# Layer norm factor passed from layer 1 to layer 2, row scaling on POOL, layer 1's sum on PE

### What does this kernel compute?

```python
x = _layernorm(x + L0(x, src, dst, W, gamma, beta))          # message sum, relu, inner layer norm
x = _layernorm(x + L1(x, W, attn_w, src, dst))               # attention: softmax over each receiver's edges
x = _layernorm(x + L2(x, src, dst, gamma, beta, W_self, W_neigh, b))
x = _layernorm(x + L3(x, edge_index, edge_type, 100000, ...))  # message sum, GRU cell

# L1: out = segment_sum(alpha[:, None] * (h @ W)[src], dst)
# L2: hn = layernorm(h) * gamma + beta
#     out = hn @ W_self + (segment_sum(hn[src], dst) / max(deg, 1)) @ W_neigh + b
```

### What was edited?

- L1: the weights of the slots are brought into columns by PE before the layer begins; POOL multiplies the sender rows in `S` by them in place, tile by tile; PE transposes the scaled rows; DVE scans them straight from PSUM. The DVE product with a broadcast weight row, and the 512 KB transfer that brought that row, are gone.
- L1: the own rows are added by PE (a product with the identity into the same PSUM banks) and not by DVE.
- L1: beside the norm's own scale it works out the factor of the next layer norm, sd / sqrt(var + eps (var + eps)), stores it as a third extra column of each row, and keeps it for the slot's own rows in `lastc`.
- L2: no statistics are taken of sender rows and own rows; POOL multiplies the sender rows by (stored factor) times (reciprocal degree) in place, and the own rows by `lastc`. The means need no subtraction, as the weights are centred.

```diff
-        DF = D + 2
+        DF = D + 3
...
-        ph["L1"] = phase(T // W, "ts wt sc y " + LN2, "ldx ldm lda sto")
+        ph["L1"] = phase(T // W, "wt ts sc y bn2 ag2 arg:2 sqj rcj nmj fd shj apa", "ldx ldm sto")
...
-        ph["L2"] = phase(T // W, "bn3 ag3 vq sq3 r3 wq wt ts sc " + LN1 + " u tr ev y " + LN2, "ldx ldm sto")
+        ph["L2"] = phase(T // W, "wt ts sc u tr ev y " + LN2, "ldx ldm sto")
...
-                    if take is not None:
-                        if q.old(g, 2):
-                            sp.wait_ge(*q.done("wt", g - 2))
-                            hold()
-                        sp.dma_start(flat(ring(A_, r % 2)), spread(take, g, W)).then_inc(rg["lda"][r], 16)
...
+                    if name == "L1":
+                        sp.wait_ge(*q.done("shj", g))
+                        hold()
...
-            SPQ.told(sp, "rk")
+            send(tkq, seq(take1_d))
...
+            def scale(out_, source, weights):
+
+                return g_.tensor_tensor(out_, source, weights.unsqueeze(2).to_broadcast([P, W, D]), ALU.mult)
+
+            def scale_tile(q, weights):
+                def f(g, r):
+                    rows = tiles(S, g, W)[:, :, 0:D]
+                    scale(rows, rows, tiles(weights, g, W)).then_inc(st["wt"], 1)
+                return f
+
+            q1, q2 = ph["L1"], ph["L2"]
+            pool.wait_ge(*V.at("rdeg"))
+            unrolled(q1.steps, [(0, scale_tile(q1, mx))])
             finish(pool, "L1")
+            hold()
             straight("G2", homei, tab12)
+
+            def scale_own(g, r):
+                pool.wait_ge(*q2.moved("ldx", g, r))
+                hold()
+                if q2.old(g, 2):
+                    pool.wait_ge(*q2.done("tr", g - 2))
+                    hold()
+                scale(ring(A_, r % 2), ring(X_, r), tiles(lastc, g, W)).then_inc(st["u"], 1)
+            pool.wait_ge(*V.at("msgs"))
+            unrolled(q2.steps, [(0, scale_tile(q2, rdeg)), (0, scale_own)])
             finish(pool, "L2")
...
+                if g == 0:
+                    v.memset(OW[:, :, :, D + 1:D + 2], 1.0)
+                v.tensor_tensor(OW[:, r, :, D:DF:2].rearrange("p t k -> p k t"), rsj[:, k, 1:4:2, :],
                                 sdj[:, k, 4:5, :].to_broadcast([P, 2, W]), ALU.mult).then_inc(st["fd"], 1)
...
+            dve.wait_ge(*PEQ.at("rdeg"))
+            do(v.tensor_copy(mx[:, :], PS[:, 7, 0:T]))
+            step(v.tensor_copy(sS[:, :], PS[:, 6, 0:T]), "rdeg")
             q = ph["L1"]
-            def weigh(g, r):
-                dve.wait_ge(*q.done("ts", g))
-                dve.wait_ge(*q.moved("lda", g, r))
-                if q.old(g, 2):
-                    dve.wait_ge(*q.done("sc", g - 2))
-                v.tensor_tensor(flat(ring(A3_, r % 2)), banks(0), flat(ring(A_, r % 2)), ALU.mult).then_inc(st["wt"], 1)
+
+            def variances(g, r):
+                dve.wait_ge(*q.done("ag2", g))
+                v.tensor_scalar(arg[:, r, 0, :], mv2[:, r, :, 1], EPS, None, ALU.add).then_inc(st["arg"], 1)
+                dve.wait_ge(*q.done("arg", g, 1))
+                v.scalar_tensor_tensor(arg[:, r, 1, :], arg[:, r, 0, :], EPS, mv2[:, r, :, 1], ALU.mult, ALU.add)\
+                    .then_inc(st["arg"], 1)
+
+            def inverses(g, r):
+                dve.wait_ge(*q.done("sqj", g))
+                v.reciprocal(rsj[:, r, 0:2], sdj[:, r, 0:2]).then_inc(st["rcj"], 1)
+
+            def means(g, r):
+                dve.wait_ge(*q.done("rcj", g))
+                v.scalar_tensor_tensor(nm2[:, r, :], mv2[:, r, :, 0], -1.0, rsj[:, r, 0, :], ALU.mult, ALU.mult)\
+                    .then_inc(st["nmj"], 1)
+
+            def next_scale(g, r):
+                dve.wait_ge(*q.done("rcj", g))
+                v.tensor_tensor(tiles(lastc, g, W), sdj[:, r, 0, :], rsj[:, r, 1, :], ALU.mult).then_inc(st["fd"], 1)
+
+            def next_column(g, r):
+                dve.wait_ge(*q.done("rcj", g))
+                if q.old(g):
+                    dve.wait_ge(*q.moved("sto", g - R, r))
+                v.tensor_tensor(OW[:, r, :, D + 1], sdj[:, r, 0, :], rsj[:, r, 1, :], ALU.mult).then_inc(st["shj"], 1)
             unrolled(q.steps, [
-                (0, weigh),
-                (2, rc_stage(q, "rc2", "sq2", sd2, rs2)),
-                (0, scan_stage(q, A2_, ("y", 2), lambda r: flat(ring(A3_, r % 2)), "wt")),
-                (2, nm_stage(q, "nm2", "rc2", mv2, rs2, nm2)),
-                (1, ya_stage(q, ybank(2), lambda r: ring(X_, r), lambda g, r: q.moved("ldx", g, r))),
-                (1, bn_stage(q, "bn2", st2, ybank(2), lambda g, r: q.done("ya", g))),
-                (1, ag_stage(q, "ag2", "bn2", st2, mv2))])
-            dve.wait_ge(*PEQ.at("rdeg"))
-            step(v.tensor_copy(sS[:, :], PS[:, 7, 0:T]), "rdeg")
+                (2, inverses),
+                (2, means),
+                (0, scan_stage(q, A2_, ("y", 2), lambda r: banks(0 if r % 2 == 0 else 6))),
+                (1, bn_stage(q, "bn2", st2, ybank(2), lambda g, r: q.done("y", g))),
+                (1, ag_stage(q, "ag2", "bn2", st2, mv2)),
+                (1, variances),
+                (2, next_column),
+                (2, next_scale)])
...
-            do(v.tensor_tensor(mx[:, :], S[:, :, D + 1], S[:, :, D + 1], ALU.mult))
-            do(v.tensor_tensor(rdeg[:, :], S[:, :, D + 1], sS[:, :], ALU.mult))
+            step(v.tensor_tensor(rdeg[:, :], S[:, :, D + 1], sS[:, :], ALU.mult), "msgs")
...
-            def message_stats(g, r):
-                if q.old(g, 1):
-                    dve.wait_ge(*q.done("ag3", g - 1))
-                for j in range(W):
-                    one = S[:, DS(g * W + j, 1), 0:D] if not isinstance(g, int) else S[:, g * W + j:g * W + j + 1, 0:D]
-                    ins = v.bn_stats(st3[:, j, :], one.rearrange("p o d -> p (o d)"))
-                ins.then_inc(st["bn3"], 1)
-
-            def message_var(g, r):
-                dve.wait_ge(*q.done("ag3", g))
-                v.tensor_tensor(rs3[:, r, :], mv3[:, r, :, 1], tiles(mx, g, W), ALU.mult).then_inc(st["vq"], 1)
-
-            def message_scale(g, r):
-                dve.wait_ge(*q.done("r3", g))
-                v.tensor_tensor(rs3[:, r, :], rs3[:, r, :], tiles(rdeg, g, W), ALU.mult).then_inc(st["wq"], 1)
             unrolled(q.steps, [
-                (0, message_stats),
-                (1, rc_stage(q, "rc1", "sq1", sd1, rs1)),
-                (4, rc_stage(q, "rc2", "sq2", sd2, rs2)),
-                (1, nm_stage(q, "nm1", "rc1", mv1, rs1, nm1)),
-                (1, rc_stage(q, "r3", "sq3", sd3, rs3)),
-                (4, nm_stage(q, "nm2", "rc2", mv2, rs2, nm2)),
-                (0, ag_stage(q, "ag3", "bn3", st3, mv3)),
-                (0, bn_stage(q, "bn1", st1, lambda r: ring(X_, r), lambda g, r: q.moved("ldx", g, r))),
-                (0, message_var),
-                (1, message_scale),
-                (3, ya_stage(q, ybank(2), lambda r: ring(X_, r))),
-                (2, scan_stage(q, A3_, ("y", 2), lambda r: banks(6))),
-                (3, bn_stage(q, "bn2", st2, ybank(2), lambda g, r: q.done("ya", g))),
-                (0, ag_stage(q, "ag1", "bn1", st1, mv1)),
-                (3, ag_stage(q, "ag2", "bn2", st2, mv2))])
+                (3, rc_stage(q, "rc2", "sq2", sd2, rs2)),
+                (3, nm_stage(q, "nm2", "rc2", mv2, rs2, nm2)),
+                (1, scan_stage(q, A3_, ("y", 2), lambda r: banks(6))),
+                (2, ya_stage(q, ybank(2), lambda r: ring(X_, r))),
+                (2, bn_stage(q, "bn2", st2, ybank(2), lambda g, r: q.done("ya", g))),
+                (2, ag_stage(q, "ag2", "bn2", st2, mv2))])
...
+            def turns1(g, r):
+                pe.wait_ge(*q.done("wt", g))
+                if q.old(g, 2):
+                    pe.wait_ge(*q.done("sc", g - 2))
+                turn(wide(0 if r % 2 == 0 else 6), S[:, g * W:(g + 1) * W, 0:D], W).then_inc(st["ts"], 1)
+
             def y1(g, r):
+                pe.wait_ge(*q.moved("ldx", g, r))
                 pe.wait_ge(*q.done("sc", g))
                 if q.old(g, 2):
                     pe.wait_ge(*q.done("apa", g - 2))
-                total(2 + 2 * (r % 2), [(ring(A2_, r % 2), w1s)], None).then_inc(st["y"], 1)
+                for hh in range(2):
+                    a = slice(4 * hh, 4 * hh + 4)
+                    yo = wide(2 + 2 * (r % 2))
+                    mm(yo[:, a, :], ident[:, :], ring(X_, r)[:, a, :], True, False)
+                    for j in range(4 * hh, 4 * hh + 4):
+                        ins = mm(yo[:, j, :], ring(A2_, r % 2)[:, j, :], w1s[:, :], False, j == 4 * hh + 3)
+                ins.then_inc(st["y"], 1)
             pe.wait_ge(*V.at("take"))
-            unrolled(q.steps, [(0, slot_rows(q, 0, freed="wt")), (1, y1)])
-            pe.wait_ge(*SPQ.at("rk"))
-            for h in range(2):
-                ins = te.transpose(PS[:, 7, h * HT:(h + 1) * HT], rkq[0:HT, h, :], ident[0:HT, 0:HT])
+            pe.wait_ge(bounce, 80 + 16 * 21)
```

(75 more changed lines are left out.)

### What does the profiler show before the change?

One profiled execution on the slowest core, in us unless ns is written; L12 is line 12 of the kernel. 1 busy time (PEld: TensorE's weight loads), 2 busy tenths in 40 slices (PEclk: granted clock), 3 DMA queues, 4 the chain that ended last, 5 costly groups with the idle time before them and its releaser, 6 DMA issues. The chain is left out here.

```text
span 3286.1 us, 50595 instructions
## 1 busy us (share of the span) xinstructions
PE 2544.2 (77%) x10375; PEld 1460.2 (44%) x10375; DVE 2839.1 (86%) x13067; ACT 2512.6 (76%) x6221; POOL 1883.0 (57%) x1727
## 2 busy tenths in 40 slices
PE   2989898988988677688812659885777888699995
PEld 1445454544545444344402554443665444344442
DVE  4999999999998899599987988998997899677775
ACT  2899999999999577788851447888998788545553
POOL 6887787777777577377750007772000777244445
PEclk9998999999998788799955769997887999899997
DMA  3565666554454444355626975555444455333331
GB/s 93 170 194 192 171 161 163 156 156 156 156 157 150 136 142 148 95 156 171 174 56 175 287 241 143 173 173 148 144 152 136 138 171 174 112 96 101 100 100 56
DMA packets 230395, 490.88 MB, mean 149 GB/s; under 512 B 54643, under 2 KB 113139, under 8 KB 230087
## 3 DMA queue, kind: packets, MB, share of 16 engines
q1 hardware_dynamic: 175536, 409.25, 38.8%
q0 software_dynamic: 51200, 77.54, 10.5%
q10 hardware_dynamic: 3350, 0.86, 0.1%
HBM read 277.95 MB, written 211.32 MB: 149 GB/s over the span
## 5 line engine op out<-in xcount | busy, mean ns | idle before, releaser
L580 POOL DMA_INDIRECT S<-t,homei x600 | 631.7, 1053 | 776.6 <-issue 769.0
L1253 PE MATMUL PS<-BUF,whT 128*128 128x512 f32 x1476 | 695.2, 603 | 4.0 <-ACT BUF L1561 4.0
L777 DVE BATCH_NORM_STATS2 st<-BUF 128x6 f32<-128x128 f32 x2952 | 600.2, 275 | 4.0 <-issue 0.4
L1268 PE MATMUL PS<-ident,BUF 128*128 128x128 f32 x2952 | 425.0, 289 | 218.7 <-ACT BUF L1561 80.6
L1268 PEld LDWEIGHTS PS<-ident,BUF 128*128 128x128 f32 x2952 | 347.1, 149 | 387.0 <-issue 218.8
L1253 PE MATMUL PS<-BUF,ident 128*128 128x512 f32 x984 | 518.4, 652 | 0.0
L1672 ACT ACTIVATE BUF<-BUF,nm,rs 128x128 f32<-128x128 f32 x984 | 392.4, 479 | 49.4 <-DVE nm L979 49.1
L1253 PE MATMUL PS<-bias,ones 3*128 3x512 bf16 x492 | 204.2, 415 | 267.5 <-ACT BUF L1561 122.1
L1253 PEld LDWEIGHTS PS<-BUF,whT 128*128 128x128 f32 x1476 | 260.8, 193 | 233.7 <-issue 226.2
L1253 PE MATMUL PS<-wsc,BUF 128*128 128x128 f32 x1968 | 363.2, 323 | 0.0
L594 POOL DMA_INDIRECT out_dram<-BUF,sci x200 | 194.3, 972 | 263.6 <-ACT BUF L1672 140.5
(11 more groups left out here) (225 smaller groups left out, 4797.7 us busy)
## 6 DMA issues: line engine op xcount, KB each, us to landing
t<-BUF SPq DMA_DIRECT2D x147, 520.0 KB
BUF<-t SPq DMA_DIRECT2D x147, 512.0 KB
t<-BUF SPq DMA_DIRECT2D x122, 512.0 KB, 6.4
BUF<-in_x_dram SPq DMA_DIRECT2D x97, 512.0 KB
out_dram<-BUF SPq DMA_DIRECT2D x97, 512.0 KB
BUF<-keep_d SPq DMA_DIRECT2D x50, 512.0 KB, 5.5
BUF<-same_d SPq DMA_DIRECT2D x25, 512.0 KB, 5.9
BUF<-take_d SPq DMA_DIRECT2D x25, 512.0 KB, 4.8
```

The costliest lines, as they stand in the source:

```text
L580: g_.indirect_dma_start(out=S[:, t, 0:width], out_offset=None, in_=table[:, :], in_offset=bass.IndirectOffsetOnAxis(ap=index[:, t:t + 1], ...
L777: ins = v.bn_stats(stats[:, j, :], src_[:, j, :])
L1253: return te.matmul(o, a, b, start=start, stop=stop)
L1268: ins = te.transpose(o[:, j, :], source[:, j, :], ident[:, :])
```

### How fast was the old version?

| | before |
|---|---|
| median of 3 runs | 3285.75 us (3281.55 to 3292.08) |
| the profiled execution's own time | 3287.87 us |
| its span in the profile | 3286.1 us |
| DVE busy | 2839.1 us (86%) |
| PE busy | 2544.2 us (77%) |
| ACT busy | 2512.6 us (76%) |
| POOL busy | 1883.0 us (57%) |
| DMA, mean | 149 GB/s |
| mean granted clock of TensorE | 0.896 of full speed |

### Faster or slower?

Faster: a run takes 2.7% less time than it did.

The changed kernel takes 3195.44 us (median of 4 runs, 3191.97 to 3200.45) against 3285.74 us before: a ratio of 0.9725 (95% interval 0.9704 to 0.9746), 90 us less.

A forecast was written before the change was run, and what follows sets the result against it. The prediction took ACT and DVE together to bound layer 2, with PE bounding it after the change, and DVE to bound layer 1. Sum: 3286 - 87 (layer 2) - 38 (layer 1) + 5 (layer 1's start) = 3166 us, range 3130 to 3220.

The forecast's parts named there:

- the side that was named: Whole kernel: faster than before, given a chance of 0.94; within 0.3% 0.03, slower 0.03.
- Main cause, layer 2: Layer 2: ACT and DVE relieved together, PE then bounds the step at 7.0 us, not 10.5; 87 us saved.
- Layer 1: Layer 1: DVE-bound steps of 7.2 us fall to 5.7 us; 25 x 1.5 = 38 us saved.
- The step that failed: Layer 2: POOL gains two passes, 4.9 us a step; DVE stays 92% busy beside POOL's work in C2.
- The smaller terms: Start of layer 1: weights pass through a transfer, PE, DVE and POOL first; 5 us lost.
- The strongest way to slower: POOL's weight-per-row products take 6 us each; layer 2 steps 12 us, layer 1 steps 7, total 3325 us; slower given 0.03.
- The milder miss: Layer 2: PE's clock stays at 0.83, giving 3200 us; no chance of its own given.
- POOL's own price: Layer 2: POOL gains two passes at about 2.4 us each, 4.9 us a step.

### Why was the prediction right in its total and wrong in layer 1?

The time, 3195 us, lies in the range that was given (3130 to 3220 us), on the side that was named, but 29 us above the 3166 us forecast. The forecast was a sum of three terms: 87 us saved in layer 2, 38 us saved in layer 1, and 5 us lost at the start of layer 1. The first held; most of the second did not come.

**Main cause, layer 2: held.** Of the 90 us gained, 81 come from layer 2, where the row scaling left ACT and the statistics left DVE in one change. The forecast said that ACT and DVE together bound layer 2 at 10.5 us a step, that both would fall below PE, and that PE at about the full clock would set some 7.0 us: 87 us saved. Measured: 7.1 us a step with PE 93% busy at clock 1.00 (79% at 0.83 before), and 81.6 us less between the first scan and the last. ACT and DVE did fall below PE's 6.7 us, but less far than forecast: 4.1 and 6.3 us a step, not 3.7 and 5.2. With layer 2 alone put back to its old form the kernel took 3276.9 us, so layer 2's part is worth 81.4 of the 90 us. With its two sets of statistics alone put back on DVE, their results unused, the kernel took 3279.2 us and DVE was 94% busy: moving the scaling from ACT to POOL brings nothing as long as DVE keeps the statistics. That taking the statistics alone from DVE would bring as little was not run; it is an estimate from ACT's 99% before.

**Layer 1: the steady step nearly held, the first steps did not.** The forecast was 5.7 us a step, 38 us saved. Measured: 5.96 us a step (7.27 before) once POOL had finished, but 43.1 us from the first scan to the fifth, where 23.8 were due. From the first scan to the last layer 1 saved 8.9 us. Of the missing 29 us, 20 came back when POOL was made to wait (below); the other 9 are steps that save 1.2 us each and not 1.5. Layer 1's part alone, with layer 2 in its old form, brought 8.4 us of the net 33 us that were forecast.

**The step that failed** is the judgement that POOL's passes cost DVE nothing, taken from C2, a pass between the two layers in which DVE stays 92% busy beside POOL. There POOL only issues transfers; in layers 1 and 2 it reads and writes rows itself. In layer 1 nothing held POOL back, so it ran all 25 passes in one go (46.4 us), and in that time DVE's operations on 8 values a row took up to 1.94 us and not 0.17 us, each ending with a POOL pass of 1.90 us. A step has five of them; twelve were hit and took 18 us more than their usual length. With POOL made to wait in each step for an operation right ahead of the scan, and nothing else changed, the small operations took 0.17 us, layer 1 lost 20.2 us between its first scan and its last, and the kernel took 3168.7 us. That makes the wait on POOL the shown cause of most of the miss.

In layer 2 the same two engines do no such harm, but they do not meet in the same way: none of DVE's 25 operations on 8 values with two operands in SBUF fell beside a POOL pass, and they took 0.17 us. What did fall beside one, the scan (2.35 us) and the addition (1.22 us), has an operand in PSUM and kept its length. So what POOL would cost the small operations there is not shown.

The Trainium skill, page "SBUF — State Buffer", section "SBUF: two separate sides", says that DVE and GpSimd (POOL) share one pair of memory ports as an exclusive lock, which a DVE operation needs in a two-port mode (one that uses this pair too), or with two SBUF inputs against a POOL operation that reads SBUF, and which is held for a whole instruction. The trace agrees in which operations are hit: those with two SBUF operands (up to 1.94 us), but not the scan and the statistics that read PSUM (2.33 and 0.28 us, as without POOL). The TENSOR_SCALAR has one SBUF input and was hit too (0.91 and 1.72 us), the reciprocal has one and was not (0.24 us); no view shows whether the first ran in a two-port mode. The trace agrees only partly in how long: with POOL's passes cut into pieces of 0.57 us most small operations waited up to about one piece, yet one TENSOR_SCALAR took 25.60 us, and the kernel came to 3199.8 us, no faster than with whole passes.

**The smaller terms.** For the new way of the weights, 5 us were allowed at the start of layer 1. The first scan came 3.8 us later than before in the profiled execution, but between 2.4 us earlier and 0.8 us later in four other runs with the same start, so a loss of 5 us is not seen. The kernel with POOL made to wait, at 3168.7 us, comes close to the 3166 us forecast partly by luck: it saved 9 us less in layer 1 and 5 us less in layer 2 than forecast and lost 3 us more behind layer 2, but it gained some 12 us between the layers that were not forecast, and the 5 us at the start were not lost.

**The strongest way to slower** supposed POOL passes of 6 us with a weight per row; they took 1.90 us. The milder miss, PE's clock staying at 0.83 in layer 2, did not come either: it was 1.00. POOL's own price was forecast too high, at 2.4 us (two passes of the 2.35 us that were read make 4.7 us, not the 4.9 that were written), and its price to DVE was left out.

### What carries over to other kernels?

Work moved to POOL was not free for DVE here while POOL itself read and wrote SBUF rows (0.17 us operations took up to 1.94): read the length of DVE's smallest operations beside such a POOL pass, not DVE's busy share, which counts the waiting as work (35.4 of 43 us busy with 66 instructions in the first steps of layer 1, 428 instructions in 110 us later). Tie a POOL producer that could run far ahead to a point in DVE's step where the operations that follow are unaffected (here the scan and the statistics); that one wait was worth 20 us in the layer. Where two engines are both at 95% and more, expect to take work from both in one change: here, relief for ACT alone, with DVE left at 94%, brought nothing.

### What did the runs show of the hardware that was not expected?

The sign could be read before the change. DVE's timeline at the end of C1, the pass before layer 1, in the kernel before, beside POOL's products with `wa_b`, and then POOL's:

```profile
1676.24 0.16 DVE L973 TENSOR_SCALAR nwt<-mv 128x16 f32<-128x16 f32 x1
1676.31 1.21 DVE L1001 SCALAR_TENSOR_TENSOR BUF<-BUF,PS 128x1024 f32<-128x1024 f32 x1
1677.44 1.26 DVE L975 TENSOR_SCALAR nwi<-nwt 128x16 int32<-128x16 int32 x1
1678.79 2.03 DVE L977 TENSOR_SCALAR rs<-nwi 128x16 int32<-128x16 int32 x1
```

```profile
1676.49 4.30 POOL L672 TENSOR_TENSOR BUF<-S,wa_b 128x1024 f32<-128x1024 f32 x2 [10.13 <-DVE sS L1073]
```

L977 ends where POOL's second product ends (1676.49 + 4.30 = 1680.79 us), and L975 at about half of POOL's 4.30 us, where the first should end. In C2, the pass between layers 1 and 2, where POOL issues transfers only, the median of either is 0.169 us. The operation at L1001, which has one operand in PSUM, keeps its 1.2 us beside POOL.

Short POOL instructions do not make the wait short in every case: one DVE operation on 8 values a row stayed under way for 25.60 us while POOL ran pieces of 0.57 us back to back, where whole passes of 1.90 us let each operation through after at most 1.94 us.
